# Up products of a gated MLP in Strassen form, with a step of two F tiles by two token blocks

## The diff under test

The up products of two F tiles by two token blocks by the two halves of D are one 2x2x2 square. Seven products of sums of weights and sums of tokens replace the eight plain ones (Winograd's form), each still three matmuls. The sums of weights and of tokens are made ahead (on VectorE, the first ones on GpSimd), the sums of the products after, on VectorE, with one copy on ScalarE for g and one for u. A step now is such a square for g and for u, with the four down products of the square of the step before between them; an expert has 8 steps and the program 72. The rests of h move from VectorE to GpSimd, the high parts of h to ScalarE. The weights come in chunks of two F tiles, four an expert, through one buffer, and the attention keeps all its inputs in SBUF. The key array, loaded twice before (`kn` and `vn`), is loaded once.

```diff
@@ -37,10 +37,14 @@
     BLK = 512
     BPB = BLK // S
     NB = B * S // BLK
-    STEPS = NB * FT
-    LAG = 2
-    LAST = STEPS - FT
-    assert D == 2 * P and S == 2 * P and NB == 4 and FT == 8 and B % 2 == 0
+    PAIRS = NB // 2
+    FP = FT // 2
+    QUADS = PAIRS * FP
+    assert D == 2 * P and S == 2 * P and NB == 4 and FT == 8 and B == 8 and QUADS == 8
+    A11, A12, A22, S1, S2, S3, S4 = range(7)
+    B11, B21, B22, T4, T1, T2, T3 = range(7)
...
+        def w_sums(eng, c):
+            eng.wait_ge(w_loaded, c * W_LOADS + W_LOADS)
+            def raw(i):
+                return w_raw[:, i, :, :]
+            eng.tensor_tensor(raw(4), raw(0), raw(3), ALU.add).then_inc(wsum_done, 1)
+            eng.tensor_tensor(raw(6), raw(1), raw(0), ALU.subtract).then_inc(wsum_done, 1)
+            eng.wait_ge(wsum_done, c * 4 + 1)
+            eng.tensor_tensor(raw(5), raw(4), raw(1), ALU.subtract).then_inc(wsum_done, 1)
+            eng.wait_ge(wsum_done, c * 4 + 3)
+            eng.tensor_tensor(raw(7), raw(2), raw(5), ALU.subtract).then_inc(wsum_done, 1)
+        def w_low(eng, c, p):
+            eng.wait_ge(w_hi_done, c * 2 + 1)
+            eng.tensor_tensor(uw_lo[p][:, 0:3], w_raw[:, 1:4], uw_hi[p][:, 0:3].bitcast(F32), ALU.subtract)
+            eng.tensor_tensor(dw_lo[:, p], d_raw[:, :, :], dw_hi[:, p].bitcast(F32), ALU.subtract)
+            eng.wait_ge(w_hi_done, c * 2 + 2)
+            eng.tensor_tensor(uw_lo[p][:, 3:7], w_raw[:, 4:8], uw_hi[p][:, 3:7].bitcast(F32), ALU.subtract).then_inc(w_ready, 1)
...
+            def load_chunk(g_src, u_src, d_src, p):
+                for gu, w in ((0, g_src), (1, u_src)):
+                    sp.dma_start(w_raw[:, 1:3, gu, :], w[:, :, p * P:(p + 1) * P]).then_inc(w_loaded, 16)
+                    sp.dma_start(w_raw[:, 0:4:3, gu, :], w[:, :, (p + FP) * P:(p + FP + 1) * P]).then_inc(w_loaded, 16)
+                sp.dma_start(d_raw[:, :, :], d_src[:, p:FT:FP, :]).then_inc(w_loaded, 16)
...
+            def product(ps, left, right, p, m, gu, begin):
+                passes = ((uw_hi, xb_lo), (uw_hi, xb_hi), (uw_lo, xb_hi))
+                for k, (w, a) in enumerate(passes):
+                    last = pe.matmul(ps[:, :], w[p][:, left, gu, :], a[m][:, right, :],
+                                     start=(begin and k == 0), stop=(k == 2), skip_group_check=True)
+                return last
+            def up(e, i, gu, after_y=0):
+                t = quad(e, i)
+                p, m = i % FP, i // FP % PAIRS
+                first = isinstance(t, int) and t == 0 and gu == 0
+                if gu == 0:
+                    if m == 0:
+                        pe.wait_ge(w_ready, e * FP + i // QUADS * FP + p + 1)
+                    if isinstance(e, int) and e == 0 and p == 0 and i < QUADS:
+                        pe.wait_ge(xblk_ready, m + 1)
+                if gu:
+                    pe.wait_ge(silu_done, t * 4 + 1)
+                elif not first:
+                    pe.wait_ge(h_done, t * 4 - 3)
+                product(pa, A11, B11, p, m, gu, True).then_inc(first_done, 1)
+                if not first:
+                    pe.wait_ge(c12_done, t * 2 + gu)
+                product(pb, S2, T2, p, m, gu, True).then_inc(up_done, 1)
+                if not first:
+                    pe.wait_ge(v_done, t * 2 + gu)
+                if after_y:
+                    pe.wait_ge(y_ready, after_y)
+                product(pc, S1, T1, p, m, gu, True).then_inc(up_done, 1)
+                if not first:
+                    pe.wait_ge(c21_done, t * 2 + gu)
+                product(pd, S3, T3, p, m, gu, True).then_inc(up_done, 1)
+                pe.wait_ge(first_copied, t * 2 + gu + 1)
+                product(pa, A12, B21, p, m, gu, False).then_inc(up_done, 1)
+                pe.wait_ge(q_done, t * 2 + gu + 1)
+                product(pb, S4, B22, p, m, gu, True).then_inc(up_done, 1)
+                pe.wait_ge(c22_done, t * 2 + gu + 1)
+                product(pd, A22, T4, p, m, gu, False).then_inc(up_done, 1)
+            def down(e, i):
+                t = quad(e, i)
+                p, opens, closes = i % FP, i % FP == 0, i % FP == FP - 1
+                for at, (tile, order) in enumerate(((1, 2), (2, 3), (0, 1), (3, 4))):
+                    f, n = ((0, 0), (1, 1), (0, 1), (1, 0))[tile]
+                    if opens and at in (0, 2):
+                        if isinstance(t, int) and t == 0:
+                            pe.wait_ge(x1_ready, B)
+                        else:
+                            pe.wait_ge(down_taken, e * PAIRS * 2 + i // FP * 2 + (-1 if at == 0 else 0))
+                    pe.wait_ge(hi_done, t * 4 + order)
...
+                        for k, w in enumerate((dw_hi, dw_lo)):
+                            pe.matmul(down_ps[n][d][:, :], w[:, p, f, d * P:(d + 1) * P], h_hi[tile][:, :],
+                                      start=(opens and at in (0, 2) and k == 0), stop=False)
+                    pe.wait_ge(lo_done, t * 4 + order)
+                    for d in range(DT):
+                        last = pe.matmul(down_ps[n][d][:, :], dw_hi[:, p, f, d * P:(d + 1) * P], h_lo[tile][:, :],
+                                         start=False, stop=(closes and at in (1, 3)))
+                    if at in (1, 3):
+                        last.then_inc(down_done, 1)
...
+            def slot(e, i, last):
+                half = i - FP if last and FP <= i < QUADS - 1 else None
+                if last and i == QUADS - 1:
+                    pe.wait_ge(h_done, quad(e, i) * 4 + 1)
+                    transpose_out(3, pa)
+                    down(e, i)
+                    return
+                up(e, i + 1, 0)
+                down(e, i)
+                if half is not None:
+                    pe.wait_ge(v_done, 2 * quad(e, i + 1) + 1)
+                    transpose_out(half, pc)
+                    up(e, i + 1, 1, half + 1)
+                else:
+                    up(e, i + 1, 1)
...
+            def copy_first(t, gu):
+                if not (isinstance(t, int) and t == 0 and gu == 0):
+                    act.wait_ge(c21_done, t * 2 + gu)
+                act.wait_ge(first_done, t * 2 + gu + 1)
+                act.copy(q_sum, pa[:, :]).then_inc(first_copied, 1)
+            def silu_11(t, i):
+                act.wait_ge(up_done, t * 12 + 4)
+                if not (isinstance(t, int) and t == 0):
+                    act.wait_ge(lo_done, t * 4 - 3)
+                act.activation(g_tile(0, i), pa[:, :], ACT.Silu).then_inc(silu_done, 1)
+            def silu_sum(tile, i, count, value):
+                act.wait_ge(count, value)
+                act.activation(g_tile(tile, i), g_tile(tile, i), ACT.Silu).then_inc(silu_done, 1)
+            def high(tile, t, i, order):
+                act.wait_ge(h_done, t * 4 + order)
+                act.copy(h_hi[tile][:, :], g_tile(tile, i)).then_inc(hi_done, 1)
+            def first_highs(t, i, after):
+                high(0, t, i, 1)
+                high(1, t, i, 2)
+                if after:
+                    copy_first(t + 1, 0)
+                high(2, t, i, 3)
...
+            def slot(e, i, last):
+                t, after = quad(e, i), not (last and i == QUADS - 1)
+                if after:
+                    silu_11(t + 1, i + 1)
+                    silu_sum(1, i + 1, c22_done, t * 2 + 3)
+                high(3, t, i, 4)
+                if i in (0, 1):
+                    w_high(e * FP + i + 2, i + 2)
+                    w_sums_high(e * FP + i + 2, i + 2)
+                if i in (5, 6) and not last:
+                    w_high(e * FP + FP + i - 5, i - 5)
+                    w_sums_high(e * FP + FP + i - 5, i - 5)
+                if isinstance(e, int) and e == 0 and i == 1:
+                    x_high(1, (B11, B21, B22))
+                if isinstance(e, int) and e == 0 and i == 2:
+                    x_sums_high(1)
+                if after:
+                    silu_sum(2, i + 1, c12_done, t * 2 + 3)
+                    silu_sum(3, i + 1, c21_done, t * 2 + 3)
+                    copy_first(t + 1, 1)
+                    if last and i >= FP:
+                        copy_out(i - FP, i - FP, pc)
+                    first_highs(t + 1, i + 1, not (last and i + 1 == QUADS - 1))
...
+            def sum_q(t, gu):
+                dve.wait_ge(first_copied, t * 2 + gu + 1)
+                dve.wait_ge(up_done, t * 12 + 6 * gu + 1)
+                dve.tensor_tensor(q_sum, q_sum, pb[:, :], ALU.add).then_inc(q_done, 1)
+            def sum_v(t, gu):
+                dve.wait_ge(up_done, t * 12 + 6 * gu + 2)
+                dve.wait_ge(q_done, t * 2 + gu + 1)
+                dve.tensor_tensor(v_sum, q_sum, pc[:, :], ALU.add).then_inc(v_done, 1)
+            def sum_22(t, gu, dst):
+                dve.wait_ge(up_done, t * 12 + 6 * gu + 3)
+                dve.wait_ge(v_done, t * 2 + gu + 1)
+                dve.tensor_tensor(dst, v_sum, pd[:, :], ALU.add).then_inc(c22_done, 1)
```

(202 more changed lines are left out.)

463 lines of the change are left out of this document (158 added, 305 removed).

## What the kernel has to compute

```python
# x, keys: (8, 256, 256) f32; Wg, Wu: (8, 256, 1024); Wd: (8, 1024, 256); Sg, Su, Sd: the same without the 8
q = x + braak_embed[braak_stages][..., None]
attn = softmax(einsum('bsd,btd->bst', q, key))
x = x + einsum('bst,btd->bsd', attn, key)
h = x
g = einsum('bsd,edf->ebsf', h, Wg)
u = einsum('bsd,edf->ebsf', h, Wu)
expert_outs = einsum('ebsf,efd->ebsd', silu(g) * u, Wd)
expert_output = einsum('be,ebsd->bsd', gating_probs, expert_outs)
shared = einsum('bsf,fd->bsd', silu(h @ Sg) * (h @ Su), Sd)
out = x + (1 - sg) * expert_output + sg * shared
```

## Where the time went without the edit

| what | before |
|---|---|
| time, median of 3 runs | 1236.66 us |
| profiled execution, own time | 1236.93 us |
| profiled execution, span | 1235.0 us |
| TensorE matmul busy, instructions | 1224.1 us (99%), 5440 |
| VectorE busy, instructions | 673.2 us (55%), 1217 |
| ScalarE busy, instructions | 270.7 us (22%), 507 |
| GpSimd busy, instructions | 5.8 us (0%), 17 |
| chain that ended last, by engine | TensorE 98%, VectorE 1% |
| chain, lines of the up and of the down matmuls | 63% and 32% |

### Its profile

One profiled execution on the slowest core, in us unless ns is written; L12 is line 12 of the kernel. 1 busy time (PEld: TensorE's weight loads), 2 busy tenths in 40 slices (PEclk: granted clock), 3 DMA queues, 4 the chain that ended last, 5 costly groups with the idle time before them and its releaser, 6 DMA issues.

```text
span 1235.0 us, 14613 instructions
## 1 busy us (share of the span) xinstructions
PE 1224.1 (99%) x5440; PEld 1014.1 (82%) x5440; DVE 673.2 (55%) x1217; ACT 270.7 (22%) x507; POOL 5.8 (0%) x17
## 2 busy tenths in 40 slices
PE   8999999999999999999999999999999999999998
PEld 6888888888888888888888888888888888888886
DVE  4754465456644564456544655465446645564443
ACT  4611131113211231113111311132112211231111
POOL 1000000000000000000000000000000000000000
PEclk9999999999999999999999999999999999999999
DMA  7320002000200020001100020002000200000000
GB/s 217 124 102 1 1 1 102 0 0 0 102 0 0 0 102 0 0 0 46 56 0 0 0 102 0 0 0 102 0 0 0 102 0 0 0 0 1 18 18 35
DMA packets 25298, 38.00 MB, mean 31 GB/s; under 512 B 1266, under 2 KB 20978, under 8 KB 25282
## 3 DMA queue, kind: packets, MB, share of 16 engines
q1 hardware_dynamic: 24928, 36.97, 8.5%
q0 software_dynamic: 352, 0.82, 0.3%
q10 hardware_dynamic: 2, 0.00, 0.0%
HBM read 35.69 MB, written 2.10 MB: 31 GB/s over the span
## 4 chain that ended last, share of the span: by engine, by line
PE 98%; DVE 1%; ACT 0%; DMA 0%; SPq 0%; issue 0%; DVEq 0%
PE bank L277 63%; PE bank L287 32%; PE bank L247 1%; PE bank L267 1%; DMA bias<-in_L_cond_braak_embed 0%; PE bank L322 0%; PE bank L255 0%; PE bank L231 0%; PE bank L237 0%; SPq L162 0%; DVE acc L481 0%; DVE h L493 0%; ACT L387 0%; DVE acc L508 0%; ACT x1hi L383 0%
## 5 line engine op out<-in xcount | busy, mean ns | idle before, releaser
L277 PE MATMUL bank<-x1lo,up_hi 128*128 128x512 f32 x1152 | 448.8, 390 | 0.9 <-DVE h L493 0.9
L277 PE MATMUL bank<-x1hi,up_lo 128*128 128x512 f32 x1152 | 448.2, 389 | 0.0
L277 PE MATMUL bank<-x1hi,up_hi 128*128 128x512 f32 x1152 | 448.2, 389 | 0.0
L493 DVE TENSOR_TENSOR h<-bank,silu 128x512 f32<-128x512 f32 x288 | 199.1, 691 | 338.9 <-PE bank L277 337.5
L387 ACT ACTIVATE silu<-bank 128x512 f32<-128x512 f32 x288 | 172.2, 598 | 786.9 <-PE bank L277 786.9
L277 PEld LDWEIGHTS bank<-x1lo,up_hi 128*128 128x128 f32 x1152 | 216.2, 188 | 46.3 <-issue 0.9
L277 PEld LDWEIGHTS bank<-x1hi,up_lo 128*128 128x128 f32 x1152 | 216.2, 188 | 45.0
L277 PEld LDWEIGHTS bank<-x1hi,up_hi 128*128 128x128 f32 x1152 | 216.2, 188 | 44.7
L287 PE MATMUL bank<-h_lo,down_hi 128*128 128x512 f32 x576 | 224.2, 389 | 0.0
L287 PE MATMUL bank<-h_hi,down_lo 128*128 128x512 f32 x576 | 224.1, 389 | 0.0
L287 PE MATMUL bank<-h_hi,down_hi 128*128 128x512 f32 x576 | 224.1, 389 | 0.0
(11 more groups left out here) (41 smaller groups left out, 152.3 us busy)
## 6 DMA issues: line engine op xcount, KB each, us to landing
up_in<-in_L_cond_Wg SPq DMA_DIRECT2D x7, 1024.0 KB, 4.8
up_in<-in_L_cond_Wu SPq DMA_DIRECT2D x7, 1024.0 KB, 6.8
down_in<-in_L_cond_Wd SPq DMA_DIRECT2D x7, 1024.0 KB, 9.0
xn<-in_x SPq DMA_DIRECT2D x8, 256.0 KB, 4.1
kn<-in_fside_BxSxS SPq DMA_DIRECT2D x8, 256.0 KB, 4.3
vn<-in_fside_BxSxS SPq DMA_DIRECT2D x8, 256.0 KB, 3.9
out<-y SPq DMA_DIRECT2D x8, 256.0 KB, 2.1
up_in<-in_L_cond_Wg SPq DMA_DIRECT2D x4, 256.0 KB, 3.1
```

The lines of the kernel that those rows point to most:

```text
L277: last = pe.matmul(ps[j % 2][:, :], w[:, at + d, f * P:(f + 1) * P], a[:, d, n * BLK:(n + 1) * BLK], start=(d == 0 and k == 0), stop=(d == ...
L493: dve.tensor_tensor(h[j % 2][:, :], u_ps[j % 2][:, :], silu[j % 2][:, :], ALU.mult).then_inc(h_done, 1)
```

## Measured

The kernel now needs 0.7% less time.

The changed kernel takes 1227.25 us (median of 5 runs, 1225.7 to 1231.2); the kernel before takes 1236.57 us on the same chip. The ratio is 0.993, 95% interval 0.9913 to 0.9948: 0.7% faster, 9.3 us of the 97.7 us of matmuls that were removed. The profiled execution took 1225.7 us, its span is 1224.0 us (before 1235.0).

A forecast was written before the change was run, and what follows sets the result against it. TensorE was taken to set the time, with bank waits on VectorE added: 1236.7 us less 97.7 of matmuls gives 1139, plus 30 of waiting makes 1169 us, start and end unchanged; 8 in 10 between 1143 and 1225.

The forecast's parts named there:

- Removed work: On TensorE, 66 matmuls a step where there were 72; 432 fewer, 97.7 us, all on the path; alone 1139 us.
- VectorE's load: Sums, products, takes and half a chunk of weights on VectorE take 12.9 of 14.93 us a step; it fits.
- takes' 0.95 us a step: Part of VectorE's work in a step: 2 x 0.95 us per block pair and four steps, put at 0.95 a step.
- the waiting: TensorE waits for banks from u's first product to the next g's last: 0.3 to 0.6 us a step, 22 to 43 us.
- some 9 us of VectorE against 9.5 us of TensorE: From u's first product to the next g's last, about eleven chained VectorE operations, set against TensorE's time there.
- Steps with weights or takes: On VectorE, steps that also carry weight sums or takes were said to have no reserve; no separate size given.
- Start and end: The time outside the 288 old steps, 64 us before, stays near 64 us.
- GpSimd and VectorE in each other's way: VectorE's two-SBUF-input operations wait out three of four GpSimd rests a step: 17.4 us a step, 1317 us; one chance in eight.
- one such wait in a step: Milder case: only one VectorE wait for a GpSimd rest in a step falls on the chain; about 1220 us.

## Review

### Why the prediction was wrong

**The cause.** The forecast was 1169 us and the measured time 1227.25. The change removes 97.7 us of matmuls and gives 81 us of that back as waits of TensorE, 49 of them at one place, the junction: the passage from u's products to the next g's. There VectorE has one in-order run of eleven operations that ends 9.36 us after the first matmul of u (9.56 in the median of the junctions), while TensorE needs 8.82 us for the 39 matmuls to the point that waits for it. Another 11 us lie before u's last product and 7 at the turn of the expert loop. The order of these operations sets the time, and in another order GpSimd's holds between them, not VectorE's total work. With two sums of u moved ahead of a product and one product of h moved behind g's sums, and one added wait that keeps GpSimd off a product, nothing left out, the kernel took 1202.52 us, and the waits at the junction fell from 49 us to 9. With the same order and no added wait, but the rests on GpSimd cut to 8 of 512 columns (which leaves most of h's rest out), it took 1169.69. The run from u's first sum to the end of g's third, 7.76 us in the changed kernel, lasts 7.16 and 7.18 us in these two. The new order alone (1227.9 us; 7.63) and the short rests alone (1221.93; 7.76) gave almost nothing, because either one leaves the run of operations too long.

**Removed work: right.** 66 matmuls for 72 in a step, 432 fewer in all, each on the path. The floor of 14.93 us a step is nearly reached once the waits go: 15.20 us with the new order and the short rests.

**VectorE's load: right, and not what mattered.** Forecast was 12.9 of 14.93 us a step; 856.7 us busy in 1100 us are 12.5 us in a step of 16.02. (The takes' 0.95 us a step in it is right, 144 of 477 ns in 72 steps, though its working, 2 x 0.95 in four steps, comes to half.) That it fits on average said nothing of the junction.

**The step that failed: the waiting, forecast at 0.3 to 0.6 us a step, 30 us in all, measured at 1.09 us a step, 81 us.** The prediction named the right place and set some 9 us of VectorE against 9.5 us of TensorE. Both ends were taken wrongly: the run of VectorE starts 1.59 to 1.9 us after u's first matmul, behind u's second product and a copy on ScalarE and, in steps with weights or takes, behind these, and it has to end at the start of the last product of g, not at its end, 39 matmuls and not 42. With dependent operations 0.79 us apart that is 9.36 to 9.67 against 8.82, a deficit where a reserve of half a microsecond had been read. The junction alone costs 0.7 us a step, 49 us; the wait before u's last product (11 us) and the turn of the expert loop (7 us) had no term of their own. With 81 us for 30, the waits account for 51 of the 58 us between 1169 and 1227.

**Steps with weights or takes, forecast to be the tight ones: wrong for the changed kernel.** By the matmul starts, seven of an expert's eight steps take 15.86 to 15.93 us alike, whether they have weights, takes or neither. In the new order with all rests it came true for the weights: with the wait added on GpSimd, 27 of the 31 us of waits before u's last product lie in the steps with weight sums.

**The turn of the expert loop: no term of the prediction.** The odd step is the first of an expert, 17.06 us on average and 17.75 in the six that follow a turn of the loop: there VectorE stands still for 1.86 us between the last product of one turn and the first sum of the next, though the copy that this sum needs ended just before that product did (583.18 and 583.25). VectorE and ScalarE at the turn, the kernel after:

```profile
582.39 0.86 DVE L681 TENSOR_TENSOR gate<-sums,gate 128x512 f32<-128x512 f32 x1
585.11 0.69 DVE L654 TENSOR_TENSOR sums<-sums,bank 128x512 f32<-128x512 f32 x1 [1.86 <-PE bank L336]
...
582.59 0.59 ACT L510 COPY sums<-bank 128x512 f32<-128x512 f32 x1 [0.65 <-DVE sums L676]
```

The row names a matmul as the releaser, but in most other steps the same sum follows the copy by 0.13 us, here by 1.93; the stop comes with the turn of the loop, six times in the program, and where the loop is left (1097.30) it is missing: the sum follows at 1098.11. The pages show what goes with it. One queue that loads instructions, the kernel after and then the new order alone:

```profile
q14 instruction: 44, 0.36, 0.1%
...
q14 instruction: 14, 0.11, 0.0%
```

In the kernel after, this queue loads 8 KB five times for every turn, three of them around the stop (580.7, 583.1 and 585.5 us), and the first instruction behind VectorE's branch comes 2.7 us after it. In the three kernels with the new order the queue is silent from 286 to 1036 us, that instruction comes after 0.2 us, as it did before the change, and TensorE's wait at the turn goes from 7 us to 0.1. A turn of VectorE's loop has 356 recorded instructions in the kernel after and 355 in these; that so small a difference decides is a guess, as no run changed it alone. By the excess of the six steps the stop costs some 11 us, so up to this much of what the new order brings is not the junction's.

**Start and end, forecast to stay near 64 us: short by about 5.** Span less the matmuls at 226.2 ns less the waits is 1224.0 - 1074.9 - 81.2 = 67.9 us, against 1235.0 - 1172.6 = 62.4 before. The first up product starts at 54.16 us, not 45.78, behind the sums and rests of the tokens, which wait for GpSimd's weights; TensorE stands still for 8.4 us, and the granted clock falls to 0.5 (1.2 GHz) for 10.2 us.

**GpSimd and VectorE in each other's way, given one chance in eight as a slower kernel: the hold is real, its price was not.** An operation of VectorE with both inputs in SBUF that meets a rest waits for its end: 1.47 us for 0.68. In the order as changed this costs 51 us of VectorE's time, but with rests of 8 columns the kernel got only 5.3 us faster. (The prediction also put the kernel at about 1220 us if one such wait in a step fell on the chain. It gave no sum for that, and the nearness to 1227.25 is luck, since in this order the holds lie beside the path.) In the new order short rests are worth 58 us (1227.9 against 1169.69): 25 of them came back when one product alone was freed of its hold by the added wait; of the other 33, 26 lie before u's last product, nearly all in the steps with weight sums, and are not split between the held weight sums and the rests that come earlier when they are short. The Trainium skill, "SBUF — State Buffer", section "SBUF: two separate sides", says that of VectorE with two SBUF inputs and GpSimd the one that starts first takes a shared port pair for its whole instruction, and the other blocks. The traces agree: beside a rest, the sums with one input in a bank keep their 0.69 us and a product with both in SBUF takes up to 1.47.

### What to carry to other kernels

Where one engine's results free another's buffers, count the reserve between two points that wait for each other: from the first event that lets the chain start, through each handoff, to the *start* of the work that needs its end; busy shares of 76% and 97% said nothing of it. A wait that goes away at one join may come back at the next one, so look at the length of the whole chain before and after, and at what the new order now meets on another engine. Two edits that bring next to nothing alone can be worth most of it together, so test them together before either is dropped. And look at the turn of a hardware loop in the trace by itself: here a stop of nearly two microseconds on one engine came with the change and went with an order of the same work.

### What the runs showed of the hardware

- Two independent operations of 512 float32 columns on VectorE start 0.60 us apart though each lasts 0.69; with a dependence between them it is 0.79 to 0.81 us.
- A rest of 512 columns on GpSimd takes 1.29 us undisturbed and 1.75 us when it meets VectorE's product; in turn that product is held. Both pay.
- In the new order an added wait on GpSimd made the kernel 25 us faster (1227.9 to 1202.52), by keeping it off VectorE's product.
- One turn of the expert loop left VectorE without work for 1.86 us while instructions were loaded (44 packets on that queue in the whole run). The first instruction behind VectorE's branch came 2.7 us after it; in the kernels of the new order, with 14 packets, and before the change it came after 0.2 us.
